# Cross-attention over eight batches: where two low-part subtractions and the transfers of the row statistics stand

## The chip, the cores and the metric

The kernel runs on one core of a Trainium2 chip. The metric is the device time of one execution in microseconds (us). Before the change it is 1995.17 us, the median of three runs (1994.71 to 1997.11). Engines are called TensorE (PE in the profile; PEld is its weight loading), VectorE (DVE), ScalarE (ACT), GpSimd (POOL) and SyncE (SP, whose DMA queue is SPq).

## The reference

For x and ctx of shape (8, 512, 1024), float32, 16 heads of 64:

```
a = layer_norm(ctx) * gamma + beta            # over the last axis
Q = x @ Wq.T;  K = a @ Wk.T;  V = a @ Wv.T    # split into 16 heads
S = Q K^T / 8, masked;  P = softmax(S)
y = x + tanh(gate) * (P V) @ Wo.T
```

## The kernel before

**Numbers in two parts.** Every float32 operand of a product is kept as a high part, rounded to the matmul's type, and a low part, the value minus the high part. A projection is then three products per block of 128 input features: high by high, low data by high weights, high data by low weights (L498, L500, L502). `x_hi`/`x_lo` and `a_hi`/`a_lo` hold a whole batch's x and normalised context, as eight blocks `i` of 128 x 512. `a_low` makes one block of `a_lo` from `cx` (the normalised context) and `a_hi`.

**Loops.** Work is cut into 64 bodies, number k = 8 b + j: batch b, pair of heads j (0 to 7, the "number" of a body in its batch). In body k TensorE computes the scores of pair k in two halves h, the values of the half before (`values`, L445 and L446, from `p_hi` and `p_lo`), the output projection of pair k - 2 (`out_step`, L451 to L455), and, as filler between these, 72 products of the Q, K and V projections of pair k + 1. Q is done first, then K, then V. The filler's pieces are set by `FILL`. The last body of a batch (j = 7, kind "switch") projects the first pair of the next batch, so it needs the next batch's `a_lo`, block by block; its filler has nine products more ahead of the second `values` of its second half.

**Softmax.** VectorE takes maxima and subtracts them, ScalarE takes exponentials and rounds (`p_hi`), GpSimd makes `p_lo` (L1183), adds up keys (`key_sums`, L1187 and L1189) and scales the output (`o_scale`, L1194, writes `r_b`). VectorE reduces the sums (`column_sums`, L899), SyncE sends them to HBM and back (`exchange_sums`, L248 and L252), VectorE inverts them. VectorE also makes the low part of Q (`q_low`, L921, two a body); the V projection overwrites the bank that the second of them reads, and waits for it.

**The next context.** In batches 1 to 6 the next batch's context is loaded by rows for the statistics, then again in turned form (`ctxT`, L266). Mean and deviation are one number per row, held one per partition. To use them on the turned form they go to HBM (`rows_out`: four DMAs of 128 numbers each, L275) and come back spread over all partitions (`rows_in`: two DMAs, L281), once for rows 0 to 255 ("pair 0") and once for 256 to 511 ("pair 1"). GpSimd then adds the mean and scales (`turned`, steps "centre" and "scale", L1215), in an order written in `TURNED_NORM`: centre 0 and scale 0 in the first half of body 3, centre 1 in its second half, scale 1 and centre 2 in the first half of body 4, and so on.

**What sets the order.** Every engine works through its own instructions in the written order, and waits at semaphores. SyncE issues all DMAs, into one queue. Its order in bodies 3 and 4 is: WV, sums out and in, rows in, ctxT (body 3), x, WQ, WK, WO, rows out of the next pair (bodies 2 and 3). WQ is used from the next body's start, WO from about its ninth us. In the switch body VectorE makes `a_lo` blocks 6 and 7 (`later_low`, L964) between accumulating and the first qt; GpSimd makes blocks 0 to 5 (L1225) ahead of its first `p_lo`.

Of the kernel before, what the change touches and what calls it, by code (L numbers as in the profile page):

```python
# [11 lines left out]
ALU = mybir.AluOpType  # L12
# [36 lines left out]


TURNED_LOADS = {2: 0, 3: 1}

LATER_LOW = range(6, KT)
ROWS_OUT, ROWS_IN = {2: 0, 3: 1}, {3: 0, 4: 1}
TURNED_NORM = {(3, 0): (("centre", 0), ("scale", 0)), (3, 1): (("centre", 1),), (4, 0): (("scale", 1), ("centre", 2)),
               (4, 1): (("scale", 2), ("centre", 3)), (5, 0): (("scale", 3),)}

# [5 lines left out]
def xattn_kernel(nc, xT, ctx, ctxT, mask, wts, gamma, beta, gate, yT, kept_hi, kept_lo, sums, rows):  # L63
    es = ExitStack()
    with es:
# [112 lines left out]
            return xlp_done, b * KT + (KT // 2 + i + 1)  # L178

        def a_low_is(b, i):  # L180
            if b == -1:
                return alv_done, i + 1
            if i in LATER_LOW:
                return alv_done, KT + b * len(LATER_LOW) + LATER_LOW.index(i) + 1
            return alp_done, b * (KT - len(LATER_LOW)) + i + 1

        def out_split(k):

# [19 lines left out]
        def _(sp):  # L208
# [44 lines left out]
                                 sums[:, g // 2].rearrange("(c j) b -> j c b", c=4)).then_inc(rx_done, 16)  # L253

            def load_ctx(b, i):
                sp.wait_ge(alv_done, KT + b * len(LATER_LOW))
                sp.nop(nofuse=True)
                ge(sp, alp_done, b * (KT - len(LATER_LOW)))
                sp.nop(nofuse=True)
                sp.dma_start(cx[:, i], ctx[bass.ds(b + 1, 1), i * P:(i + 1) * P].rearrange("a p d -> p (a d)")  # L260
                             ).then_inc(ctx_ld[i], 16)
# [3 lines left out]
                for s in (2 * pair, 2 * pair + 1):  # L265
                    sp.dma_start(cx[:, s], ctxT[b + 1, s]).then_inc(turned_ld[pair], 16)  # L266

            def rows_out(b, pair):
                sp.wait_ge(rstd_done, b * 2 + 3 + pair)
                sp.wait_ge(z_done, b * TB + TB)  # L270
                n = 2 * (b - 1) + pair
                ge(sp, row_in, n * 32)
                for s in (2 * pair, 2 * pair + 1):
                    for c, one in enumerate((nmean, rstd)):
                        sp.dma_start(rows[c, s].rearrange("(p o) -> p o", o=1), one[:, s:s + 1]).then_inc(row_out, 16)  # L275

            def rows_in(b, pair):
                n = 2 * (b - 1) + pair
                sp.wait_ge(row_out, n * 64 + 64)
                for c, one in enumerate((mean_row, rstd_row)):  # L280
                    sp.dma_start(one[:, pair * 2 * P:(pair + 1) * 2 * P],  # L281
                                 rows[c:c + 1, 2 * pair:2 * pair + 2].rearrange("o s p -> o (s p)").to_broadcast((P, 2 * P))
                                 ).then_inc(row_in, 16)
# [52 lines left out]
            def batch(b):  # L336
                for j in range(PAIRS):
                    k = b * PAIRS + j
                    if k == PAIRS:
                        m = NUMBER[WO, PAIRS - 1]  # L340
                        sp.dma_start(w_raw[:, m % 2], wts[WO][PAIRS - 1]).then_inc(w_ld[m % 2], 16)
                        keep_split(m - 1)
                    if k == PAIRS + 1:
                        keep_split(NUMBER[WO, PAIRS - 1])
                    load_kept(WV, (j + 1) % PAIRS, k)
                    exchange_sums(k - 1)
                    if j in ROWS_IN:
                        rows_in(b, ROWS_IN[j])
                    if j == 0:
                        next_mask(b)  # L350
                    for s in CTX_LOADS[1].get(j, ()):
                        load_ctx(b, s)
                    if j in TURNED_LOADS:
                        load_turned(b, TURNED_LOADS[j])
                    if 2 <= j <= 5:
                        load_x(b, j - 2)
                    load_kept(WQ, (j + 2) % PAIRS, k)
                    load_kept(WK, (j + 2) % PAIRS, k)
                    if k == PAIRS + 1:
                        sp.wait_ge(w_out[WO], 32 * PAIRS)  # L360
                    if k > PAIRS:
                        load_kept(WO, (j - 1) % PAIRS, k)
                    if j == 1:
                        store_y(b - 1, k)
                    if j in ROWS_OUT:
                        rows_out(b, ROWS_OUT[j])

            def last_batch():
                b = B - 1
# [498 lines left out]
        def _(dve):  # L868
# [90 lines left out]
                    dve.wait_ge(ahv_done, len([n for n in range(i + 1) if n not in FIRST_HIGH]))  # L959
                dve.tensor_tensor(blocks(a_lo[:, i]), at(i), f32(blocks(a_hi[:, i])), ALU.subtract).then_inc(alv_done, 1)  # L960

            def later_low(b, i):
                dve.wait_ge(ah_done, b * KT + (len(FIRST_HIGH) + i + 1))
                dve.tensor_tensor(blocks(a_lo[:, i]), at(i), f32(blocks(a_hi[:, i])), ALU.subtract).then_inc(alv_done, 1)  # L964

            def mask_factor(b, parity):
                dve.wait_ge(mask_ld, b * 16 + 32)
                dve.nop(nofuse=True)
# [30 lines left out]
            def body(k, b, j, kind):  # L999
                begun = not (isinstance(k, int) and k == 0)  # L1000
                stats = {} if b == B - 1 else ROW_STATS[b > 0]
                block_maxima(k, 0, 0)
                block_maxima(k, 0, 1)
                group_maxima(k, 0)
                if b == 0 and j == 6:
                    norm_quarter(NORM[j, 0])
                key_maxima(k, 0)
                spread_maxima(k, 0)
                if k < 2:
                    v_low(k)  # L1010
                subtract(k, 0, 0)
                subtract(k, 0, 1)
                if b == 0 and j == 5:
                    norm_quarter(NORM[j, 0])
                if kind == "prepare":
                    accumulate(k, 0, 0, 0, 0, b % 2)
                if k >= 2:
                    v_low(k)
                if begun:
                    o_add(k - 1, 1)  # L1020
                    column_sums(k - 1, 1)
                if kind == "prepare":
                    accumulate(k, 0, 1, 1, 0, b % 2)
                else:
                    accumulate_both(k, b, j, 0, kind)
                if kind == "switch":
                    for i in LATER_LOW:
                        later_low(b, i)
                for i in stats.get((j, 0), ()):
                    row_stats(b, i)  # L1030
                if stats and (j, 0) in MOMENTS[b > 0]:
                    row_moments(b, MOMENTS[b > 0][j, 0])
                if stats and j == MASK_BODY[b > 0]:
                    mask_factor(b, (b + 1) % 2)
                q_low(k, 0)
                block_maxima(k, 1, 0)
                block_maxima(k, 1, 1)
                group_maxima(k, 1)
                key_maxima(k, 1)
                q_low(k, 1)  # L1040
                spread_maxima(k, 1)
                subtract(k, 1, 0)
                subtract(k, 1, 1)
                if b == 0 and (j, 1) in NORM:
                    norm_quarter(NORM[j, 1])
                if begun:
                    inverse_sums(k - 1)
                accumulate_both(k, b, j, 1, kind)
                k_low(k, 0)
                k_low(k, 1)  # L1050
                o_add(k, 0)
                column_sums(k, 0)
                for i in stats.get((j, 1), ()):
                    row_stats(b, i)
# [117 lines left out]
        def _(pool):  # L1172
# [55 lines left out]
            def body(k, b, j, kind):  # L1228
                begun = not (isinstance(k, int) and k == 0)
                split_w(b, WV, j + 1)  # L1230
                if kind in ("prepare", "ready"):
                    for i in range(3):
                        x_low(b, i, (b + 1) % 2)
                if kind == "switch":
                    for i in range(KT - len(LATER_LOW)):
                        a_low(b, i)
                p_low(k, 0, 0)
                p_low(k, 0, 1)
                key_sums(k, 0)
                if (j, 0) in MOMENTS[b > 0] and b < B - 1:  # L1240
                    deviations(b, MOMENTS[b > 0][j, 0])
                if 0 < b < B - 1:
                    for step, s in TURNED_NORM.get((j, 0), ()):
                        turned(step, b, s)
                split_w(b, WQ, j + 2)
                if kind in ("prepare", "ready"):
                    for i in range(3, KT):
                        x_low(b, i, (b + 1) % 2)
                split_w(b, WK, j + 2)
                if begun:  # L1250
                    o_scale(k - 1)
                p_low(k, 1, 0)
                p_low(k, 1, 1)
                if begun:
                    o_low(k - 1)
                split_w(*out_split(k + 1))
                key_sums(k, 1)
                if 0 < b < B - 1:
                    for step, s in TURNED_NORM.get((j, 1), ()):
                        turned(step, b, s)  # L1260
# [66 lines left out]
```

## Time and profile before

| | |
|---|---|
| runs | 1997.11, 1995.17, 1994.71 us |
| profiled execution | 1997.11 us, span 1995.2 us, granted clock 0.993 |
| busy share of the span | PE 97%, VectorE 82%, GpSimd 78%, ScalarE 64% |
| 16 DMA engines | 53.6% in the SyncE queue, 179 GB/s |
| chain that ended last | PE 78%, VectorE 10%, DMA 4%, ScalarE 4%, GpSimd 2% |

The table is an average over all 64 bodies. A body's length comes from the windows that are cut at its first score product (L425). "a <- b" is output and input of an instruction; a bracket at the end of a row gives the engine's idle time ahead of it and what ended that.

### The profile page before, as it was taken

The page shows a single profiled execution, that of the slowest core. Times are in us where ns is not written, and L with a number is a line of the kernel's source. Part 1 is how long each engine was busy: PE and PEld are TensorE (multiplying, and loading weights), DVE is VectorE, ACT ScalarE, POOL GpSimd, SP SyncE. Part 2 cuts the span into 40 slices and gives each one's busy share as a digit, 9 for nine tenths or more (in the row PEclk, how much of TensorE's full clock was granted, in tenths as well). Part 3 has the DMA queues.
Part 4 walks back from the last instruction along what each step waited for, and adds up shares of the span by engine and source line. Part 5 has one row for each costly group of instructions (what it writes and reads, how often), then busy time and mean ns, then how long its engine had stood idle before and what let it go on. Part 6 is the DMA issues. An engine that isn't in the chain of part 4 may idle for free.

```text
span 1995.2 us, 26143 instructions
## 1 busy us (share of the span) xinstructions
PE 1937.2 (97%) x8528; PEld 1574.9 (79%) x8528; DVE 1643.5 (82%) x2103; ACT 1286.7 (64%) x2375; POOL 1561.5 (78%) x837
## 2 busy tenths in 40 slices
PE   7899999999999999999999999999999999999997
PEld 5787778778788887887878787888878888788886
DVE  7688778878788888888888888888888888878878
ACT  5777766658656585565855667665676567756554
POOL 3999996689867996778976889668886689866664
PEclk9999999999999999999999999999999999999999
DMA  7567646664366544574356753466434774435422
GB/s 265 200 233 248 209 142 242 196 160 170 102 248 198 171 156 145 199 229 157 135 178 215 187 184 125 169 241 168 177 129 151 249 191 146 150 128 191 157 101 107
DMA packets 150039, 356.67 MB, mean 179 GB/s; under 512 B 63504, under 2 KB 67600, under 8 KB 149008
## 3 DMA queue, kind: packets, MB, share of 16 engines
q1 hardware_dynamic: 149904, 354.99, 53.6%
q8 instruction: 70, 1.15, 0.2%
q14 instruction: 65, 0.53, 0.1%
HBM read 303.54 MB, written 51.39 MB: 178 GB/s over the span
## 4 chain that ended last, share of the span: by engine, by line
PE 78%; DVE 10%; DMA 4%; ACT 4%; POOL 2%; issue 1%; SPq 0%; POOLq 0%; DVEq 0%; ACTq 0%
PE pj L498 14%; PE pj L500 14%; PE pj L502 14%; PE sc L451 5%; PE sc L455 5%; PE sc L452 5%; PE sc L425 5%; PE sc L426 5%; PE pv L445 5%; PE pv L446 5%; DMA w_lo<-kept_lo 3%; DVE mq L871 3%; DVE xy L938 1%; DVE a_lo L964 1%; PE pj L434 1%
## 5 line engine op out<-in xcount | busy, mean ns | idle before, releaser
L1183 POOL TENSOR_TENSOR p_lo<-prob,p_hi 128x1024 fp32r<-128x1024 f32 x256 | 618.2, 2429 | 139.1 <-ACT p_hi L675 139.1
L498 PE MATMUL pj<-a_hi,w_hi 128*128 128x512 f32 x1024 | 402.8, 393 | 20.2 <-DVE qt L921 19.9
L502 PE MATMUL pj<-a_hi,w_lo 128*128 128x512 f32 x1024 | 401.5, 392 | 0.0
L500 PE MATMUL pj<-a_lo,w_hi 128*128 128x512 f32 x1024 | 400.9, 392 | 0.0
L871 DVE TRANSPOSE_TENSOR_REDUCE mq<-sc 128x32 f32<-128x1024 f32 x256 | 304.3, 1226 | 79.9 <-PE sc L426 79.1
L670 ACT ACTIVATE prob<-prob 128x1024 f32<-128x1024 f32 x256 | 271.5, 1061 | 101.1 <-DVE prob L893 100.7
L938 DVE SCALAR_TENSOR_TENSOR xy<-sc,tg_b,xy 128x1024 f32<-128x1024 f32 x244 | 305.6, 1272 | 22.8 <-PE sc L455 16.4
L893 DVE TENSOR_TENSOR prob<-sc,m_b 128x1024 f32<-128x1024 f32 x256 | 301.5, 1219 | 4.4
L1187 POOL TENSOR_TENSOR prob<-prob 128x1024 f32<-128x1024 f32 x126 | 301.8, 2396 | 0.0
L675 ACT CAST p_hi<-prob 128x1024 fp32r<-128x1024 f32 x256 | 269.5, 1053 | 3.8
L498 PEld LDWEIGHTS pj<-a_hi,w_hi 128*128 128x128 f32 x1024 | 192.9, 188 | 65.9 <-issue 23.5
L1194 POOL TENSOR_TENSOR r_b<-o,r_b 128x512 f32<-128x512 f32 x62 | 81.0, 1307 | 208.8 <-DVE r_b L910 208.8
L502 PEld LDWEIGHTS pj<-a_hi,w_lo 128*128 128x128 f32 x1024 | 193.1, 189 | 41.7
L500 PEld LDWEIGHTS pj<-a_lo,w_hi 128*128 128x128 f32 x1024 | 193.1, 189 | 41.0
L498 PE MATMUL pj<-x_hi,w_hi 128*128 128x512 f32 x512 | 207.7, 406 | 11.9 <-DVE x_lo L950 8.5
L681 ACT CAST qt<-pj 64x512 fp32r<-64x512 f32 x128 | 74.3, 580 | 222.7 <-PE sc L426 187.0
L445 PE MATMUL pv<-p_hi,v_st 128*128 128x512 f32 x512 | 201.7, 394 | 5.1 <-POOL p_lo L1183 4.8
L451 PE MATMUL sc<-o_hi,w_hi 128*128 128x512 f32 x494 | 197.4, 400 | 8.1 <-DMA w_lo<-kept_lo 6.3
L425 PE MATMUL sc<-qt,kt 128*128 128x512 f32 x512 | 200.3, 391 | 4.1 <-DVE prob L893 3.4
L500 PE MATMUL pj<-x_lo,w_hi 128*128 128x512 f32 x512 | 201.9, 394 | 0.0
L502 PE MATMUL pj<-x_hi,w_lo 128*128 128x512 f32 x512 | 201.9, 394 | 0.0
L446 PE MATMUL pv<-p_lo,v_st 128*128 128x512 f32 x512 | 201.0, 392 | 0.0
(130 smaller groups left out, 3747.3 us busy)
## 6 DMA issues: line engine op xcount, KB each, us to landing
w_hi<-kept_hi SPq DMA_DIRECT2D x224, 512.0 KB, 3.8
w_lo<-kept_lo SPq DMA_DIRECT2D x224, 512.0 KB, 5.0
xy<-in_xT SPq DMA_DIRECT2D x32, 512.0 KB, 6.0
cx<-in_ctx SPq DMA_DIRECT2D x32, 512.0 KB, 5.9
kept_hi<-w_hi SPq DMA_DIRECT2D x32, 512.0 KB, 5.4
kept_lo<-w_lo SPq DMA_DIRECT2D x32, 512.0 KB, 6.1
out_y<-xy SPq DMA_DIRECT2D x7, 2048.0 KB, 9.8
cx<-in_ctxT SPq DMA_DIRECT2D x24, 512.0 KB, 5.3
```

The lines of the kernel that those rows point to most:

```text
L425: pe.matmul(sc[:, s], kt[:, h, 0, cols], qt[:, h, 0], start=True, stop=False)
L445: pe.matmul(pv[h][:, 0], w, p_hi[:, s], start=s == 0, stop=False)
L446: mm = pe.matmul(pv[h][:, 0], w, p_lo[:, s], start=False, stop=s == TB - 1)
L451: pe.matmul(dst, w_hi[:, slot, cols], hi, start=first, stop=False)
L498: pe.matmul(dst, w_hi[:, w, cols], s_hi[:, i], start=i == 0, stop=False)
L500: pe.matmul(dst, w_hi[:, w, cols], s_lo[:, i], start=False, stop=False)
L502: mm = pe.matmul(dst, w_lo[:, w, cols], s_hi[:, i], start=False, stop=i == KT - 1)
L871: dve.tensor_reduce(out=mq[:, 2 * i:2 * i + 2], in_=sc[:, 2 * i:2 * i + 2].rearrange("p s (b j) -> p s b j", j=32), op=ALU.max, axis=mybir ...
L893: dve.tensor_tensor(prob[:, h, 2 * i:2 * i + 2], sc[:, 2 * i:2 * i + 2], m_b[:].rearrange("p (o t) -> p o t", o=1).to_broadcast((P, 2, T)) ...
L938: dve.scalar_tensor_tensor(out=y, in0=sc[:, 2 * where:2 * where + 2], scalar=tg_b[:, bass.ds(parity, 1)], in1=y, op0=ALU.mult, op1=ALU.add ...
L1183: pool.tensor_tensor(p_lo[:, 2 * i:2 * i + 2], prob[:, h, 2 * i:2 * i + 2], f32(p_hi[:, 2 * i:2 * i + 2]), ALU.subtract).then_inc(pl_done, 1)
L1187: pool.tensor_tensor(prob[:, h, 0:2], prob[:, h, 0:2], prob[:, h, 2:4], ALU.add).then_inc(sum_done, 1)
```

## The change

Two things move. First, the two `a_lo` blocks 6 and 7 of the seven switch bodies go from VectorE (`later_low`) to GpSimd, between its two `p_lo` of the first half. Second, rows out and rows in are one step (`spread_rows`), in bodies 3 and 4, behind the exchange of the sums: four DMAs out, a wait until all have landed, two DMAs in. The semaphores' counts follow.

```diff
-LATER_LOW = range(6, KT)
-ROWS_OUT, ROWS_IN = {2: 0, 3: 1}, {3: 0, 4: 1}
+SPREAD_ROWS = {3: 0, 4: 1}
...
         def a_low_is(b, i):
-            if b == -1:
-                return alv_done, i + 1
-            if i in LATER_LOW:
-                return alv_done, KT + b * len(LATER_LOW) + LATER_LOW.index(i) + 1
-            return alp_done, b * (KT - len(LATER_LOW)) + i + 1
+            return (alv_done, i + 1) if b == -1 else (alp_done, b * KT + i + 1)
...
             def load_ctx(b, i):
-                sp.wait_ge(alv_done, KT + b * len(LATER_LOW))
+                sp.wait_ge(alv_done, KT)
                 sp.nop(nofuse=True)
-                ge(sp, alp_done, b * (KT - len(LATER_LOW)))
+                ge(sp, alp_done, b * KT)
...
-            def rows_out(b, pair):
+            def spread_rows(b, pair):
                 sp.wait_ge(rstd_done, b * 2 + 3 + pair)
                 sp.wait_ge(z_done, b * TB + TB)
                 n = 2 * (b - 1) + pair
...
                 for s in (2 * pair, 2 * pair + 1):
                     for c, one in enumerate((nmean, rstd)):
                         sp.dma_start(rows[c, s].rearrange("(p o) -> p o", o=1), one[:, s:s + 1]).then_inc(row_out, 16)
-
-            def rows_in(b, pair):
-                n = 2 * (b - 1) + pair
                 sp.wait_ge(row_out, n * 64 + 64)
...
                     exchange_sums(k - 1)
-                    if j in ROWS_IN:
-                        rows_in(b, ROWS_IN[j])
+                    if j in SPREAD_ROWS:
+                        spread_rows(b, SPREAD_ROWS[j])
...
                         store_y(b - 1, k)
-                    if j in ROWS_OUT:
-                        rows_out(b, ROWS_OUT[j])
...
-                if kind == "switch":
-                    for i in LATER_LOW:
-                        later_low(b, i)
...
                 if kind == "switch":
-                    for i in range(KT - len(LATER_LOW)):
+                    for i in range(6):
                         a_low(b, i)
                 p_low(k, 0, 0)
+                if kind == "switch":
+                    a_low(b, 6)
+                    a_low(b, 7)
                 p_low(k, 0, 1)
```

SyncE from the end of body 2 to body 3's loads, in batch 1. First as it stands before (`rows<-nmean` and `rows<-rstd` are rows out, `w_raw<-rows` is rows in):

```order
L275 DMA rows<-nmean 128x1
L275 DMA rows<-rstd 128x1
L275 DMA rows<-nmean 128x1
L275 DMA rows<-rstd 128x1
L235 DMA w_hi<-kept_hi 128x1024
L236 DMA w_lo<-kept_lo 128x1024
L248 DMA sums<-rq 128x32
L252 DMA r_four<-sums 32x4x16 x4
L281 DMA w_raw<-rows 128x256 x2
L266 DMA cx<-in_ctxT 128x1024 x2
L288 DMA xy<-in_xT 128x1024
L235 DMA w_hi<-kept_hi 128x1024
```

And with the change:

```order
L229 DMA w_hi<-kept_hi 128x1024
L230 DMA w_lo<-kept_lo 128x1024
L242 DMA sums<-rq 128x32
L246 DMA r_four<-sums 32x4x16 x4
L269 DMA rows<-nmean 128x1
L269 DMA rows<-rstd 128x1
L269 DMA rows<-nmean 128x1
L269 DMA rows<-rstd 128x1
L272 DMA w_raw<-rows 128x256 x2
L260 DMA cx<-in_ctxT 128x1024 x2
L279 DMA xy<-in_xT 128x1024
L229 DMA w_hi<-kept_hi 128x1024
```

Rows out has moved from ahead of WV and the sums to directly ahead of rows in, so that nothing is issued between the two.

GpSimd in the switch body of batch 1, before (from the last `key_sums` of the body ahead to the first of this one):

```order
L1187 TENSOR_TENSOR prob<-prob 128x1024
L1189 TENSOR_TENSOR prob<-prob 128x512
L1225 TENSOR_TENSOR a_lo<-cx,a_hi 128x512 x6
L1183 TENSOR_TENSOR p_lo<-prob,p_hi 128x1024 x2
L1187 TENSOR_TENSOR prob<-prob 128x1024
```

And with the change:

```order
L1169 TENSOR_TENSOR prob<-prob 128x1024
L1171 TENSOR_TENSOR prob<-prob 128x512
L1207 TENSOR_TENSOR a_lo<-cx,a_hi 128x512 x6
L1165 TENSOR_TENSOR p_lo<-prob,p_hi 128x1024
L1207 TENSOR_TENSOR a_lo<-cx,a_hi 128x512 x2
L1165 TENSOR_TENSOR p_lo<-prob,p_hi 128x1024
L1169 TENSOR_TENSOR prob<-prob 128x1024
```

Two more `a_lo` stand between the two `p_lo`.

VectorE in the same body, before:

```order
L938 SCALAR_TENSOR_TENSOR xy<-sc,tg_b,xy 128x1024 x2
L964 TENSOR_TENSOR a_lo<-cx,a_hi 128x512 x2
L921 TENSOR_TENSOR qt<-pj,qt 64x512
L871 TENSOR_REDUCE mq<-sc 128x32 x2
L877 TENSOR_REDUCE m_four<-mq 128x16
L883 TENSOR_REDUCE m_all<-m_four 32x16
L921 TENSOR_TENSOR qt<-pj,qt 64x512
```

And with the change:

```order
L927 SCALAR_TENSOR_TENSOR xy<-sc,tg_b,xy 128x1024 x2
L910 TENSOR_TENSOR qt<-pj,qt 64x512
L860 TENSOR_REDUCE mq<-sc 128x32 x2
L866 TENSOR_REDUCE m_four<-mq 128x16
L872 TENSOR_REDUCE m_all<-m_four 32x16
L910 TENSOR_TENSOR qt<-pj,qt 64x512
```

The two `a_lo` ahead of the first qt are gone. TensorE's and ScalarE's instructions stay in their order.

## Rows read from the trace of the kernel before

**Rows 1.** Windows of six ordinary bodies, 560.03 to 738.24 us; the sum row, busy us by engine.
```profile
sum 178.21, PE 178.21 PEld 145.83 DVE 150.50 ACT 116.04 POOL 145.61; mean PE 29.70 PEld 24.30 DVE 25.08 ACT 19.34 POOL 24.27
```

**Rows 2.** Windows of the switch bodies of batches 1 to 6; the sum row.
```profile
sum 205.67, PE 189.01 PEld 150.90 DVE 167.68 ACT 141.60 POOL 169.91; mean PE 31.50 PEld 25.15 DVE 27.95 ACT 23.60 POOL 28.32
```

**Rows 3.** Windows of bodies 11, 12, 28, 35, 44 and 52; the sum row.
```profile
sum 187.37, PE 181.07 PEld 146.75 DVE 153.35 ACT 106.62 POOL 158.23; mean PE 30.18 PEld 24.46 DVE 25.56 ACT 17.77 POOL 26.37
```

**Rows 4.** List of waits: total us, times, longest.
```profile
PE pj L498 <- DVE qt L921: 19.9, 9, 2.8
...
PE sc L451 <- DMA w_lo<-kept_lo: 6.3, 5, 2.0
```

**Rows 5.** Timeline, VectorE, switch body of batch 1: start, us, instruction.
```profile
510.31 4.09 DVE L964 TENSOR_TENSOR a_lo<-cx,a_hi 128x512 fp32r<-128x512 f32 x2
...
518.65 0.69 DVE L921 TENSOR_TENSOR qt<-pj,qt 64x512 fp32r<-64x512 f32 x1
```

**Rows 6.** Timeline, TensorE, the same body: last score product, first V product.
```profile
512.49 0.39 PE L426 MATMUL sc<-qt,kt 128*128 128x512 f32 x1
...
519.50 0.55 PE L498 MATMUL pj<-a_hi,w_hi 128*128 128x512 f32 x1 [2.76 <-DVE qt L921]
```

**Rows 7.** Window behind that wait: length, busy us by engine, granted clock, DMA.
```profile
519.50:523.20 3.70, 3.70 (x9) 2.90 (x10) 3.60 (x6) 1.27 (x2) 0.82 (x1) 0.54 0.39 156
```

**Rows 8.** Timeline of an ordinary body, 11: last score product, second qt.
```profile
389.85 0.39 PE L426 MATMUL sc<-qt,kt 128*128 128x512 f32 x1
...
393.13 0.69 DVE L921 TENSOR_TENSOR qt<-pj,qt 64x512 fp32r<-64x512 f32 x1
```

**Rows 9.** Timeline, GpSimd, switch body of batch 1.
```profile
503.47 7.58 POOL L1225 TENSOR_TENSOR a_lo<-cx,a_hi 128x512 fp32r<-128x512 f32 x6
511.01 5.66 POOL L1183 TENSOR_TENSOR p_lo<-prob,p_hi 128x1024 fp32r<-128x1024 f32 x2
```

**Rows 10.** DMA view, us to landing of transfers issued at 1587.96, 1590.75, 646.07, 647.96, 1609.88.
```profile
w_lo<-kept_lo SPq DMA_DIRECT2D x1, 512.0 KB, 5.6
rows<-rstd SPq DMA_DIRECT2D x1, 0.5 KB, 11.6
w_lo<-kept_lo SPq DMA_DIRECT2D x1, 512.0 KB, 6.7
rows<-rstd SPq DMA_DIRECT2D x1, 0.5 KB, 10.3
w_lo<-kept_lo SPq DMA_DIRECT2D x1, 512.0 KB, 8.7
```

**Rows 11.** Line 248, sums out, 63 times.
```profile
DMA to landing us min/median/max: 1.4/1.4/4.0
```

**Rows 12.** Timeline, SyncE's queue, bodies 3 and 4 of batch 6.
```profile
1606.95 0.90 SPq L281 DMA_DIRECT2D w_raw<-rows  x2
...
1632.12 0.32 SPq L248 DMA_DIRECT2D sums<-rq  x1
...
1635.37 0.90 SPq L281 DMA_DIRECT2D w_raw<-rows  x2
```

**Rows 13.** Timeline, GpSimd, the same two bodies.
```profile
1612.13 4.90 POOL L1215 TENSOR_TENSOR cx<-cx,w_raw 128x1024 f32<-128x1024 f32 x2 [1.72 <-DMA w_raw<-rows]
...
1618.24 4.77 POOL L1183 TENSOR_TENSOR p_lo<-prob,p_hi 128x1024 fp32r<-128x1024 f32 x2
...
1626.68 1.29 POOL L1189 TENSOR_TENSOR prob<-prob 128x512 f32<-128x512 f32 x1
```

**Rows 14.** Timeline, TensorE: body 4's start and its two uses of p_lo.
```profile
1620.70 0.39 PE L425 MATMUL sc<-qt,kt 128*128 128x512 f32 x1
...
1623.65 0.39 PE L445 MATMUL pv<-p_hi,v_st 128*128 128x512 f32 x1
...
1625.46 0.39 PE L445 MATMUL pv<-p_hi,v_st 128*128 128x512 f32 x1
```

**Rows 15.** Timeline, VectorE: column sum in body 4 of batch 6.
```profile
1631.28 0.71 DVE L899 TRANSPOSE_TENSOR_REDUCE rq<-prob 128x16 f32<-128x512 f32 x1
```

More of the change, by code:

```diff
@@ L960, in a_low @@
                 dve.tensor_tensor(blocks(a_lo[:, i]), at(i), f32(blocks(a_hi[:, i])), ALU.subtract).then_inc(alv_done, 1)
-            def later_low(b, i):
-                dve.wait_ge(ah_done, b * KT + (len(FIRST_HIGH) + i + 1))
-                dve.tensor_tensor(blocks(a_lo[:, i]), at(i), f32(blocks(a_hi[:, i])), ALU.subtract).then_inc(alv_done, 1)
             def mask_factor(b, parity):
```

## The prediction

> **What bounds the kernel now.** I first cut the trace at the start of each body (its first score product on TensorE) and read the windows. An ordinary body lasts 29.70 us and TensorE is busy in all of it: six sum to 178.21 us, with 178.21 of PE [rows 1]. So TensorE bounds the kernel, and a change can only give back what its idle stretches hold, or open new ones. Two kinds of body are longer. The switch bodies (the last of a batch) of batches 1 to 6 sum to 205.67 us, 27.5 over six ordinary ones [rows 2]; six bodies of number 3 or 4 sum to 187.37, 9.2 over [rows 3]. The list of waits names both: TensorE waited 19.9 us for qt of VectorE, up to 2.8 at a time, and 6.3 us for the weights `w_lo<-kept_lo`, five times [rows 4].
>
> Then I read one of each closely. In batch 1's switch body VectorE spends 4.09 us on two `a_lo` blocks, and the second qt subtraction starts only at 518.65 [rows 5]; TensorE's V projection has waited 2.76 us for it when it starts at 519.50 [rows 6]. The wait has an aftermath: in the 3.70 us behind it the granted clock is 0.54 of full speed, near the 1.2 GHz level and not at the 2.4 of the other stretches [rows 7], which loses 3.70 x 0.46 = 1.7 us more. For the low weights the cause is what is issued 0.5 us behind them: four `rows` transfers of 0.5 KB, the last of which lands 10.3 to 11.6 us after its issue [rows 10].
>
> **Part 1: two a_lo blocks leave VectorE, in seven switch bodies.** In an ordinary body the second qt starts at 393.13, 3.28 us after the last score product at 389.85 [rows 8]. In the switch body that product is at 512.49 [rows 6], so without the 4.09 us qt starts at 515.77 and ends 0.69 later, 516.46. The V projection is reached at 519.50 - 2.76 = 516.74: the wait goes, and the slow clock with it. That is worth up to 27.5 us, no more, since TensorE fills an ordinary body.
>
> Late next is GpSimd. Its p_lo pair starts at 511.01, straight behind six `a_lo` of 7.58 us, 1.26 each [rows 9]. One p_lo of 2.39 (half of a pair of 4.77, [rows 13]), two `a_lo`, one p_lo: the ends are 513.4, 515.9 and 518.3. TensorE wants block 7 three products of 0.23 us ahead of the V projection, 516.05, and the second p_lo six products behind its start, 518.1. With a hop of a semaphore in each I take 0.7 us for both (0 to 1.5). Six bodies: 27.5 - 4.2 = 23.3 gained. In batch 0's body TensorE doesn't wait for qt, and GpSimd gets 2.5 us more to do: I take 0.9 lost (0 to 2.5, near the 0.7 of the others). Part 1 is -22.4 us (-15 to -27).
>
> Here the Trainium skill is weighed. Beside VectorE's `a_lo` the p_lo pair took 5.66 us, not 4.77 [rows 9, 13]. The "GPSIMD Engine Reference" (Specifications) has GpSimd share its SBUF interfaces with VectorE and contend with VectorE instructions that have two SBUF inputs. By that the 0.9 us go with the change, as the trace's 4.77 suggests; were the long p_lo GpSimd's own, six bodies would lose up to 0.9 each, 5 us.
>
> **Part 2: the output weights' low half.** Today the four `rows` go 0.5 us behind it; after the change they go behind the exchange of sums, when it has long landed. The 9.2 us go (0 to -9.2). I take all of it, because the ordinary bodies, with the same loads and no `rows` near, show no such wait.
>
> **Part 3: rows out and rows in at one place.** In bodies 3 and 4 of batches 1 to 6, 12 times, SyncE now issues the four `rows` behind the exchange of sums, waits until all have landed, and only then issues `rows` in. Queued behind on SyncE: the ctxT and x loads, WQ and WK for the next body, WO. Queued on GpSimd: centre steps, then r_b and both p_lo, which TensorE needs.
>
> Worked out in batch 6: body 4 starts at 1620.70 [rows 14], body 3 29.70 earlier, at 1591.00. In body 4 sums go out at 1632.12 and SyncE is through at 1635.37, 14.67 after the start [rows 12]; in body 3 that is at 1606.95 today, as sums crawl behind `rows`, which ends. So the first `rows` goes at 1605.67.
> How long until the last has landed, X? In one group the last lands at 1590.75 + 11.6 = 1602.35, 8.8 after the low weights ahead (1587.96 + 5.6); in the quickest it is 647.96 + 10.3 = 658.26 against 646.07 + 6.7 = 652.77, 5.5 [rows 10]. These 5.5 to 8.8 the four need once they are at the head of the queues; I take the middle, 7.2, and 1.4 for the way of a transfer through empty queues, from sums [rows 11]: X = 8.6, with 6.9 and 10.2 as near bounds. The fourth goes 1.4 after the first (two issues take 0.90, [rows 12]), so the far bounds are 1.4 + 1.4 = 2.8 from below, with a landing like that of sums, and 1.4 + 11.6 = 13 from above, with today's.
> From the issue of `rows` in to centre's start it is 1612.13 - 1606.95 = 5.18 [rows 12, 13]. So centre starts at 1605.67 + 8.6 + 5.18 = 1619.45, 7.3 late. GpSimd runs back to back from there (p_lo starts 6.11 after centre, halves of 2.39): the halves end at 1627.95 and 1630.33, and TensorE wants them at 1623.65 and 1625.46 [rows 13, 14]. A wait of 4.3 and one of 0.6: 4.9. WQ's low half, issued at 1609.88, landed after 8.7 [rows 10]; 7.3 later is 1625.9, wanted 1.1 ahead of p_lo: 3.4, inside the 4.3 and not on top.
> Body 4: TensorE is 4.9 late. GpSimd's key sums end 5.0 after p_lo (1627.97 against 1623.01 today), at 1635.3; 0.7 on VectorE for the column sum [rows 15], 3.25 for the exchange: `rows` at 1639.3. Plus 8.6 and 5.18: 1653.0. One centre of 2.4, then r_b and p_lo, 3.7: 1659.1, where TensorE wants it at 1623.65 + 29.7 + 4.9 + 0.7 = 1658.95; the second half is 0.8 late. I take 1.0.
> For the slow clock after such a wait I add 0.7 of the 1.7, since TensorE waits for p_lo in part of it. Together 6.6 per batch, 39.6 in all. Each us of X moves it by 6 to 12.
>
> **Sum.** -22.4 - 9.2 + 39.6 = +8.0. The profiled execution took 1997.11, its span 1995.2 and 1.9 around it: 2005.1. It was the slowest of the three runs shown; from their median, 1995.17, it is 2003.2. I predict 2003 us.
>
> **Rivals.**
> (A) `rows` land quickly in empty queues. Today they always have weights ahead and behind. With X = 4.3 or less p_lo is in time and nothing of part 3 is left: -31.6, 1964; with X = 6.5 it is 2.9 per batch: 1981. Against it: the weights around them lose some 7 us only where `rows` are, so these are what is slow. For it: nowhere are `rows` alone.
> The Trainium skill's "DMA: Bandwidth & Descriptors" (Latency and other measured facts) speaks for it: reaching HBM takes 0.2 us on average and 2 us at high load, and with less load the fixed cost is smaller. By that X is 3 to 4 us and the time 1964.
> (B) Both bodies lose in full: X over 10, and the wait for WQ adds to that for p_lo. Then 4.9 + 1.6 + 1.7 in body 3 and 3.0 in body 4, 11 per batch: 66 - 31.6 = +34, 2029. It decides from where SyncE's blocked loads land over 4 us past TensorE's need.
> (C) The switch gain turns into a wait for GpSimd (block 7 or p_lo 2 us late): part 1 is only -10, the time 2015.
>
> **Chances.** Forecast (X 7.6 to 10, 1994 to 2018) 0.45; A 0.28; B 0.18; C 0.09. About 4 us (0.2%) can't be told from no change. Break-even is X near 7.8. Faster 0.33, same 0.13, slower 0.54. Range 1970 to 2028.
>
> **What would show it.** Right: switch bodies of 29.7 to 30.6 us without a wait for qt; behind body 3 of batches 1 to 6 a wait of 4 to 5 us for WQ's weights or p_lo; `rows` landing 6 to 9 us after issue; centre starting near 28.5 us into body 3. Wrong: landings under 5 us (A), over 10 us lost per batch in bodies 4 and 5 (B), a wait for a_lo or p_lo over 1 us in the switch bodies (C).

## The result, and the profile after

The changed kernel takes 2042.35 us, the median of four runs (2040.28 to 2044.86); the kernel before took 1994.94 on the same chip (1991.62 to 1997.11). The ratio is 1.024, with a 95% interval of 1.0221 to 1.0259: slower by 47 us. The prediction had the direction, and it had the landing of the rows as what holds up SyncE's queue. It missed which late arrival TensorE pays for, the slow clock behind it and so the size: 2003 us was forecast, with 2028 as the end of the range.

The page and the chain of waits of the changed kernel. In the chain, DMA has gone from 4% to 12% and GpSimd from 2% to 12%:

```profile
span 2041.2 us, 26143 instructions
PE 1956.4 (96%) x8528; PEld 1583.0 (78%) x8528; DVE 1617.1 (79%) x2089; ACT 1287.7 (63%) x2375; POOL 1570.1 (77%) x851
PE 55%; POOL 12%; DMA 12%; DVE 11%; ACT 4%; SPq 3%; issue 3%; POOLq 0%; DVEq 0%; ACTq 0%
```

The sum rows of the windows, six bodies each, batches 1 to 6: bodies 3, bodies 4, bodies 5, switch bodies.

```profile
sum 178.19, PE 178.19 PEld 145.82 DVE 151.78 ACT 107.76 POOL 94.27; mean PE 29.70 PEld 24.30 DVE 25.30 ACT 17.96 POOL 15.71
sum 228.75, PE 194.13 PEld 155.11 DVE 150.71 ACT 106.62 POOL 173.43; mean PE 32.36 PEld 25.85 DVE 25.12 ACT 17.77 POOL 28.91
sum 205.34, PE 190.23 PEld 150.91 DVE 148.37 ACT 106.64 POOL 196.02; mean PE 31.71 PEld 25.15 DVE 24.73 ACT 17.77 POOL 32.67
sum 182.93, PE 181.74 PEld 145.38 DVE 143.35 ACT 141.58 POOL 178.33; mean PE 30.29 PEld 24.23 DVE 23.89 ACT 23.60 POOL 29.72
```

Six ordinary bodies are 178.2 us [rows 1]. The switch bodies came down from 205.67 [rows 2] to 182.93, a gain of 22.7. The bodies of [rows 3] are gone from the list, 9.2. Bodies 4 lose 228.75 - 178.2 = 50.6, bodies 5 lose 27.1, together 77.7. The balance is -22.7 - 9.2 + 77.7 = +45.8, and the spans of the two profiled executions differ by 2041.2 - 1995.2 = 46.0: nothing else is in it.

The list of waits (total us, times, longest), to be held against [rows 4]:

```profile
PE pj L487 <- DMA w_lo<-kept_lo: 47.4, 12, 6.5
PE pv L434 <- POOL p_lo L1165: 5.5, 8, 1.7
PE pj L487 <- DVE qt L910: 3.6, 3, 1.6
POOL cx L1197 <- DMA w_raw<-rows: 116.9, 12, 12.5
```

TensorE's wait for qt fell from 19.9 to 3.6. New are 12 waits for WQ's low half, in bodies 4 (4.98 to 6.54 us each, 34.6 in all) and bodies 5 (1.13 to 2.60, 12.8 in all). GpSimd's wait for the rows is 9.7 us a time, yet TensorE hardly waits for `p_lo`.

One of the twelve, body 3 into body 4 of batch 6 (1629.21 and 1658.90 are their starts). SyncE's queue, then GpSimd, then the landings of the four low halves issued from 1658.20 on, then TensorE: start, us, instruction, and in brackets the idle time ahead.

```profile
1643.95 0.36 SPq L269 DMA_DIRECT2D rows<-nmean  x1
...
1645.31 0.43 SPq L269 DMA_DIRECT2D rows<-rstd  x1
1652.38 3.80 SPq L272 DMA_DIRECT2D w_raw<-rows  x2
1656.22 0.91 SPq L260 DMA_DIRECT2D cx<-in_ctxT  x2
...
1658.20 0.58 SPq L230 DMA_DIRECT2D w_lo<-kept_lo  x1
...
1660.56 4.76 POOL L1197 TENSOR_TENSOR cx<-cx,w_raw 128x1024 f32<-128x1024 f32 x2 [11.93 <-DMA w_raw<-rows]
...
1666.49 4.68 POOL L1165 TENSOR_TENSOR p_lo<-prob,p_hi 128x1024 fp32r<-128x1024 f32 x2
...
DMA to landing us min/median/max: 8.8/10.7/12.9
...
1660.49 0.39 PE L415 MATMUL sc<-qt,kt 128*128 128x512 f32 x1
1667.06 0.79 PE L487 MATMUL pj<-x_hi,w_hi 128*128 128x512 f32 x1 [6.18 <-DMA w_lo<-kept_lo]
...
1669.36 0.63 PE L434 MATMUL pv<-p_hi,v_st 128*128 128x512 f32 x1
```

The rows go out at 1643.95 and the last has landed at 1652.38, 8.43 us later; meanwhile SyncE issues nothing. Rows in, ctxT, x and WQ follow. WQ's low half is issued 28.99 us into body 3, against 1609.88 - 1591.00 = 18.88 before, and lands 8.8 us later (the least of the four landings shown); TensorE wanted it at 1660.7 and gets it at 1667.06. `p_lo` (its first half) is ready by 1668.8, 7.0 us after the 1661.85 at which TensorE would have wanted it, but TensorE itself comes only at 1669.36. So two late arrivals lie side by side: TensorE pays for the first of them, then works at half speed, and by then the second is there. Windows behind the wait, and from the first row's issue to the last landing (length, busy us by engine, granted clock, DMA share, GB/s):

```profile
1667.06:1673.20 6.14, 6.14 (x15) 4.75 (x15) 4.56 (x8) 1.34 (x7) 6.14 (x4) 0.50 1.00 402
1643.95:1652.38 8.43, 8.43 (x39) 6.90 (x38) 7.13 (x12) 3.74 (x12) 4.50 (x4) 1.00 0.06 2
```

For 6.14 us the granted clock is 0.50, the 1.2 GHz level: 3.1 us lost on top of the 6.18, 9.3 of the 9.4 by which the body is long (39.06 - 29.70). The second row shows that the 16 DMA engines were busy for 6% while everything waited for four transfers of 0.5 KB.

### The profile page after: what moved, and what is told of

Same layout as the page of the kernel before. It is cut to its first block, busy times and chain, and to the rows that moved or that the text cites. A ratio compares the mean times of both kernels' runs of the same rounds, so it can differ in the third digit from the quotient of the medians.

```text
span 2041.2 us, 26143 instructions
## 1 busy us (share of the span) xinstructions
PE 1956.4 (96%) x8528; PEld 1583.0 (78%) x8528; DVE 1617.1 (79%) x2089; ACT 1287.7 (63%) x2375; POOL 1570.1 (77%) x851
## 3 DMA queue, kind: packets, MB, share of 16 engines
q1 hardware_dynamic: 149904, 354.99, 50.6%
## 4 chain that ended last, share of the span: by engine, by line
PE 55%; POOL 12%; DMA 12%; DVE 11%; ACT 4%; SPq 3%; issue 3%; POOLq 0%; DVEq 0%; ACTq 0%
PE pj L487 10%; PE pj L489 10%; PE pj L491 10%; DMA rows<-rstd 5%; PE pv L434 4%; PE sc L440 4%; PE sc L444 4%; PE sc L441 4%; POOL a_lo L1207 3%; PE pv L435 3%; POOL p_lo L1165 3%; PE sc L414 3%; PE sc L415 3%; DVE mq L860 3%; DMA w_raw<-rows 2%
## 5 line engine op out<-in xcount | busy, mean ns | idle before, releaser
L1165 POOL TENSOR_TENSOR p_lo<-prob,p_hi 128x1024 fp32r<-128x1024 f32 x256 | 612.0, 2405 | 121.5 <-ACT p_hi L664 121.5
L487 PE MATMUL pj<-x_hi,w_hi 128*128 128x512 f32 x512 | 214.4, 419 | 59.3 <-DMA w_lo<-kept_lo 47.4
L434 PE MATMUL pv<-p_hi,v_st 128*128 128x512 f32 x512 | 207.3, 405 | 5.8 <-POOL p_lo L1165 5.5
L489 PE MATMUL pj<-x_lo,w_hi 128*128 128x512 f32 x512 | 206.9, 404 | 0.0
L491 PE MATMUL pj<-x_hi,w_lo 128*128 128x512 f32 x512 | 206.2, 403 | 0.0
L1197 POOL TENSOR_TENSOR cx<-cx,w_raw 128x1024 f32<-128x1024 f32 x48 | 114.6, 2394 | 117.4 <-DMA w_raw<-rows 116.9
```

The lines of the kernel that those rows point to most:

```text
L434: pe.matmul(pv[h][:, 0], w, p_hi[:, s], start=s == 0, stop=False)
L487: pe.matmul(dst, w_hi[:, w, cols], s_hi[:, i], start=i == 0, stop=False)
L489: pe.matmul(dst, w_hi[:, w, cols], s_lo[:, i], start=False, stop=False)
L491: mm = pe.matmul(dst, w_lo[:, w, cols], s_hi[:, i], start=False, stop=i == KT - 1)
L1165: pool.tensor_tensor(p_lo[:, 2 * i:2 * i + 2], prob[:, h, 2 * i:2 * i + 2], f32(p_hi[:, 2 * i:2 * i + 2]), ALU.subtract).then_inc(pl_done, 1)
```

## The experiments

A ratio is to the kernel before in the same comparison. Body losses are sums over batches 1 to 6, over 29.70 us a body; the changed kernel's are 50.6 (bodies 4) and 27.1 (bodies 5).

### The two halves apart

The changed kernel with `rows_out` and `rows_in` where they were (the rest of the edit splits `spread_rows` again):

```diff
-SPREAD_ROWS = {3: 0, 4: 1}
+ROWS_OUT, ROWS_IN = {2: 0, 3: 1}, {3: 0, 4: 1}
...
```

> The a_lo part alone (rows out and rows in as in the kernel before). Theory T, the parts add up and stand in different bodies: the switch bodies go from 33.0-35.9 to 30.5 us, 22.7 us gained in all, about 1972 us; the waits of TensorE for w_lo of the output weights (6 us) stay. Rival U, the a_lo part costs something in other bodies and so explains part of the loss: above 1985 us.

Measured: 1967.72 us, ratio 0.9883 (0.9869 to 0.9898), span 1966.1. The sum row of its switch bodies:

```profile
sum 183.05, PE 181.68 PEld 145.39 DVE 143.39 ACT 141.65 POOL 178.48; mean PE 30.28 PEld 24.23 DVE 23.90 ACT 23.61 POOL 29.75
```

183.05, as in the changed kernel. The loss of the bodies of [rows 3], 9.2 in the kernel before, is 1.7 here (bodies 28, 35 and 44), though the rows still stand behind WO's load. So moving the rows could earn only 1.7 in that run, not 9.2. Most of the rest belongs to the one execution of [rows 3]: in this comparison the medians differ by 24.0, of which 22.6 are the switch bodies', so the kernel before lost some 3 us in those bodies (an estimate, 1.4 + 1.7), and its medians in the later comparisons, 1994.35 and 1998.43 against 1991.74 here, show how it varies. Whether some of it went with the late switch bodies stays open. The other half alone is the kernel before with `spread_rows`:

```diff
-ROWS_OUT, ROWS_IN = {2: 0, 3: 1}, {3: 0, 4: 1}
+SPREAD_ROWS = {3: 0, 4: 1}
...
```

> The merged rows step alone (a_lo blocks 6 and 7 still on VectorE). T: bodies 4 and 5 of batches 1 to 6 lose 77.7 us over ordinary ones and 9.2 us of w_lo waits go, +68.5, about 2063 us. U: the loss needs both parts together, then under 2045 us.

Measured: 2055.27 us, ratio 1.0317 (1.03 to 1.0335), where 2063 was expected. Bodies 4 lose 44.1, bodies 5 25.9, together 70.0, where the changed kernel loses 77.7. So the rows step loses nearly as much by itself, and the loss is in the rows; the 7.7 us between the two are not explained.

### The same two steps, the rows ahead of the exchange

```diff
                     load_kept(WV, (j + 1) % PAIRS, k)
+                    if j in ROWS_AT:
+                        rows_out(b, ROWS_AT[j])
                     exchange_sums(k - 1)
-                    if j in SPREAD_ROWS:
-                        spread_rows(b, SPREAD_ROWS[j])
+                    if j in ROWS_AT:
+                        rows_in(b, ROWS_AT[j])
...
```

> The changed kernel, but rows out stand behind WV and ahead of the exchange of sums in bodies 3 and 4 and rows in behind it, so the landing runs while SyncE waits for the sums anyway. T (what costs is the landing during which SyncE and GpSimd stand still): no wait for WQ or p_lo, no wait for output weights, all 22.7 + 9.2 us gained, 1963 to 1967 us, sums landing in 3 to 5 us instead of 1.4. Rival V (the sums behind the rows become late and hold up r_b and GpSimd): 1985 us or more, a wait of GpSimd for r_b or cx that is longer than before.

Measured: 1965.87 us, ratio 0.9874 (0.9859 to 0.9889), the best of all, and better than both kernels. SyncE's queue in body 3 of batch 6 (start 1563.83), GpSimd's centre step there, the landings of all 48 rows transfers, and the sum row of its bodies 4:

```profile
1564.97 1.47 SPq L269 DMA_DIRECT2D rows<-nmean  x1
...
1567.43 0.43 SPq L269 DMA_DIRECT2D rows<-rstd  x1
1575.25 0.32 SPq L242 DMA_DIRECT2D sums<-rq  x1
...
1578.81 0.90 SPq L275 DMA_DIRECT2D w_raw<-rows  x2
...
1584.05 4.89 POOL L1202 TENSOR_TENSOR cx<-cx,w_raw 128x1024 f32<-128x1024 f32 x2 [0.82 <-DMA w_raw<-rows]
...
DMA to landing us min/median/max: 4.5/7.3/9.9
...
sum 178.20, PE 178.20 PEld 145.86 DVE 151.52 ACT 106.06 POOL 161.03; mean PE 29.70 PEld 24.31 DVE 25.25 ACT 17.68 POOL 26.84
```

The last of the four rows is issued at 1567.43. SyncE then waits for VectorE's sums in any case, until 1575.25, and the rows land meanwhile, as slow as ever (7.3 us in the median): the last is there 8.7 us behind its issue, at 1576.1, before the exchange is through. The sums, expected to land in 3 to 5 us behind them, took 1.7 us here and 1.4 to 3.2 in the twelve bodies. Rows in go straight behind the exchange, 15.0 us into the body where the changed kernel has 23.2, and every body is 29.7.

### Which late counts: WQ's load or GpSimd

WQ's load issued behind rows out but ahead of the wait and of rows in:

```diff
                     load_kept(WQ, (j + 2) % PAIRS, k)
+                    if j in ROWS_AT:
+                        rows_in(b, ROWS_AT[j])
...
```

> The changed kernel, but SyncE issues ctxT, x and WQ between rows out and rows in, so that WQ isn't held up by the landing. T2 (WQ and p_lo are late by nearly the same, so taking away one brings up the other): the wait for WQ goes and one of 6 to 8 us for p_lo stands in its place, 2030 to 2050 us. Rival W (the wait for WQ's weights is the loss): 1975 to 1990 us.

Measured: 2087.2 us, ratio 1.0481 (1.0466 to 1.0497), 37 us over the range expected. Its waits:

```profile
PE pv L439 <- POOL p_lo L1170: 78.2, 16, 7.8
PE pj L492 <- DMA w_lo<-kept_lo: 12.3, 6, 3.1
POOL cx L1202 <- DMA w_raw<-rows: 155.0, 12, 16.1
```

Rows in of bodies 3 are issued hardly later (10.0 us behind the first row in the mean, 9.7 in the changed kernel), but now the large loads are ahead of them: GpSimd's centre starts 9.1 to 10.5 us behind that issue, not 5.7 to 8.2. So GpSimd runs later still, and the wait came back larger as one for `p_lo`, 7.1 to 7.9 us in bodies 4 and 4.6 to 5.0 in bodies 5. The lateness of GpSimd, hidden in the changed kernel, is enough by itself to stop TensorE. The opposite cure moves GpSimd's steps behind `p_lo`:

```diff
-TURNED_NORM = {(3, 0): (("centre", 0), ("scale", 0)), (3, 1): (("centre", 1),), (4, 0): (("scale", 1), ("centre", 2)),
-               (4, 1): (("scale", 2), ("centre", 3)), (5, 0): (("scale", 3),)}
+TURNED_NORM = {(3, 1): (("centre", 0),), (4, 0): (("scale", 0), ("centre", 1)), (4, 1): (("scale", 1), ("centre", 2)),
+               (5, 0): (("scale", 2), ("centre", 3)), (5, 1): (("scale", 3),)}
```

> The changed kernel, but GpSimd's centre and scale steps stand half a body to a body later, so that it doesn't wait for rows in ahead of p_lo. T2: p_lo is in time, TensorE still waits 5 to 6.5 us and 1 to 2.6 us for WQ with the slow clock behind it, 2030 to 2042 us. Rival (GpSimd's lateness is the loss): 1990 us or less.

Measured: 2076.34 us, ratio 1.0412 (1.039 to 1.0434), a miss. Bodies 4 lose 44.2 and bodies 5 10.9, but bodies 6 now lose 55.3:

```profile
PE sc L440 <- DVE prob L882: 44.5, 10, 7.1
PE pj L487 <- DMA w_lo<-kept_lo: 37.8, 12, 5.8
```

The new wait comes from the edit: the last scale step in (5, 1) makes the normalised context late, and ScalarE and VectorE's maxima stand behind it in body 6. Both cures together, in the same form:

> Both together: WQ ahead of rows in, centre and scale later. T2: neither wait is left, 1963 to 1975 us. If the slow clock or the blocked SyncE queue cost something of its own: above 1985 us.

Measured: 2045.98 us, ratio 1.0261 (1.0239 to 1.0284), far over the 1963 to 1975 expected, again with 57.9 lost in bodies 6; bodies 4 lose 25.7, bodies 5 0.5. To get rid of the side effect, the last scale step was kept in (5, 0):

```diff
-               (5, 0): (("scale", 2), ("centre", 3)), (5, 1): (("scale", 3),)}
+               (5, 0): (("scale", 2), ("centre", 3), ("scale", 3))}
```

> The changed kernel with the centre and scale steps of GpSimd each moved one half body later, as in the run e5_centre_later, but with the last scale step kept in the first half of body 5 (e5 put it in the second half, and body 6 then lost 9 us on the stretch from z_done over ScalarE to VectorE's maxima). Theory W (what TensorE waits for first in body 4 is WQ's low half, which SyncE issues late): the waits for it of 4 to 5.8 us in body 4 stay as in e5, bodies 4 are 36 to 38 us (7.3 over 29.7), bodies 5 31 to 32, body 6 back at 29.7: 1966 + 6 x (7.3 + 1.8) = 2020 (2010 to 2030). Theory G (late GpSimd is what counts): bodies 4 and 5 at 29.7 to 32, 1966 to 1985. If body 6 still loses 9 us, the explanation of that loss by the last scale step is wrong.

Measured: 2045.05 us, ratio 1.0234 (1.0213 to 1.0256). Bodies 6 are back at 29.7, which confirms what was said of the scale step. Bodies 4 lose 54.0, bodies 5 24.6: 78.6, as the changed kernel's 77.7. The size expected, 2020, was a miss; but the waits show which late arrival TensorE pays for:

```profile
PE pj L487 <- DMA w_lo<-kept_lo: 53.9, 12, 7.1
PE pv L434 <- POOL p_lo L1165: 4.1, 4, 1.4
```

GpSimd's wait for the rows has left its list altogether, `p_lo` holds TensorE for 4.1 us in all (3.3 in the kernel with the rows ahead of the exchange, which loses nothing), and nothing is won. WQ's late loads by themselves make the whole loss, and the run with WQ's load ahead shows that GpSimd's lateness can do so too. Either is enough, so both must go. And with WQ's load ahead as well:

> As the run e6_both (WQ's load issued ahead of the wait for rows, and the centre steps a half body later), with the last scale step kept in the first half of body 5. Theory W and G together (the loss of the change needs both cures, and nothing else is in it): bodies 4 as in e6, 32.6 to 34.6 us, 4.3 over, bodies 5 at 30, body 6 at 29.7: 1966 + 6 x 4.6 = 1993 (1985 to 2002), faster than the kernel before only if body 4's remaining wait shrinks too. If body 6 still loses 9 us the time is 2045 again.

Measured: 2007.0 us, ratio 1.0042 (1.0026 to 1.0058), where 1993 was expected. Bodies 4 still lose 38.8, against 25.7 in the run with both cures before it; in bodies 3 WQ's low half lands 16.4 us behind its issue in the mean here and 15.2 there, and why stays open. SyncE's queue in batch 6, the landing of the WQ low half issued at 1620.22, the DMA share and GB/s in 40 slices of 0.365 us from 1616.4 on, and TensorE's list of waits:

```profile
1616.49 0.36 SPq L269 DMA_DIRECT2D rows<-nmean  x1
...
1618.32 0.90 SPq L260 DMA_DIRECT2D cx<-in_ctxT  x2
...
1620.22 0.73 SPq L230 DMA_DIRECT2D w_lo<-kept_lo  x1
1626.71 1.11 SPq L275 DMA_DIRECT2D w_raw<-rows  x2
...
w_lo<-kept_lo SPq DMA_DIRECT2D x1, 512.0 KB, 16.4
...
DMA  2130122000000770163242226248000825999998
GB/s 19 17 11 1 1 2 2 0 0 0 0 0 0 45 45 0 56 67 34 22 45 11 34 22 45 11 34 45 11 11 0 101 34 202 415 382 393 382 303 359
...
PE pj L492 <- DMA w_lo<-kept_lo: 23.9, 7, 4.6
```

ctxT, x and WQ are issued within 5 us behind the first row, and yet until rows in can go at 1626.71 no slice moves over 67 GB/s; full flow, 300 to 415 GB/s, begins 12 us behind the first row. An early place in the queue helps little to what stands behind the rows: in bodies 3 WQ's low half is issued 10.3 us earlier than in the run before, and lands 2.7 us earlier (20.7 us behind the first row in the mean, not 23.4).

### Why four transfers of 0.5 KB take so long

The transfers write 128 values of 4 bytes side by side. In the next four kernels their destination or size changes. Rows in stays in its place with the same size, but reads from ctx: these kernels leave out the statistics, so they show how long the transfers take and are no kernels to use. First, values 512 bytes apart:

```diff
-sp.dma_start(rows[c, s].rearrange("(p o) -> p o", o=1), one[:, s:s + 1]).then_inc(row_out, 16)
+sp.dma_start(rows[c, s, :, 0:1], one[:, s:s + 1], allow_slow_non_contiguous=True).then_inc(row_out, 16)
...
-    rows = nc.dram_tensor("rows", (2, TB, P), F32, kind="Internal").ap()
+    rows = nc.dram_tensor("rows", (2, TB, P, P), F32, kind="Internal").ap()
...
```

> The changed kernel with rows out written 512 bytes apart in HBM (still 4 bytes each, 128 per transfer), rows in read from ctx instead, so the statistics are left out. Theory S (writes of 4 bytes are slow because they fall on the same lines as their neighbours): all four land within 4 us of the first issue instead of 9.6, and the time falls below 1985 us. Rival (each 4-byte write is slow by itself): 9 to 10 us and 2042 us as now.

Measured: 1966.98 us (one run; before 1994.35). Second, 64 bytes of a constant tile per partition (`rows` of (2, TB, P, 16)):

```diff
-sp.dma_start(rows[c, s].rearrange("(p o) -> p o", o=1), one[:, s:s + 1]).then_inc(row_out, 16)
+sp.dma_start(rows[c, s], ident[:, 0:16]).then_inc(row_out, 16)
...
```

> The changed kernel with rows out as four transfers of 128 x 64 bytes of a constant tile, packed, rows in read from ctx, so the statistics are left out. Both S and the size rival expect a landing like that of sums, 1.4 to 2 us each, all four within 4 us of the first issue, no wait for WQ or p_lo, 1963 to 1970 us. If the landing stays at 9 us it is the number of writes and not their size.

Measured: 1967.17 us, one run. Then the 4-byte values 64 and 32 bytes apart, the last dimension of `rows` being 16 and 8:

> As the run e7_4_bytes_spaced (same 128 values of 4 bytes written per transfer, the reading back replaced by a read of the same size from ctx, so the second norm is not that of the reference), but with the written values 64 bytes apart instead of 512. If what makes the packed writes slow is that several of them fall into one stretch of 64 bytes, these land in 1.5 us as at 512 bytes, and the time is 1966 to 1970. If the stretch is larger (512 bytes), they land in 3 us or more.

> As e11_4_bytes_64_apart with 32 bytes between the written values, so that two share a stretch of 64 bytes (16 did in the packed form). If the number that share one decides, the landings lie between: 2 to 3 us. If any sharing costs in full, 5 us or more; if the stretch is 32 bytes or less, 1.5 us as before.

Measured: 1968.68 and 1966.83 us (before 2001.38), one run each. The landings of line 269 in the trace of the changed kernel:

```profile
DMA to landing us min/median/max: 5.6/6.7/9.6
```

At 512 bytes apart (64 bytes apart, and the 64 bytes per partition, have the same least and median, with 3.0 and 2.9 at most):

```profile
DMA to landing us min/median/max: 1.4/1.5/3.2
```

At 32 bytes apart:

```profile
DMA to landing us min/median/max: 1.4/1.7/3.2
```

Same number of values, same source, same queue, same place in the order: the distance of what they write differs, and 6.7 us become 1.5. From the first issue to the last landing the four take 8.4 to 11.5 us packed and 2.8 to 4.4 at 512 bytes apart. Where rows in reads from can't be the reason, as it is issued only when they have landed. At 32 bytes apart, two values in each 64 bytes, the 5 us or more of "any sharing costs in full" didn't come; between 4 and 32 bytes nothing was tried. What the DMA engines do meanwhile is in their share in tenths over 40 slices, and under it the packets, MB and share of the queue; the changed kernel from 1643.95 to 1652.37 (0.21 us a slice):

```profile
DMA  3121403021030000000000000000000000000000
q1 hardware_dynamic: 864, 0.02, 5.9%
```

and with the values 512 bytes apart, from 1610.02 to 1612.89 (0.07 us a slice):

```profile
DMA  3342000523015410001530000441000054000000
q1 hardware_dynamic: 864, 0.02, 17.2%
```

864 packets in both, and 5.9% of 16 x 8.42 us is 7.9 us of work, as is 17.2% of 16 x 2.87. The packets take no longer. Packed, they are through after 13 slices, 2.7 us, and then no packet is seen for 5.7 us until the landing is reported. So the time doesn't lie in the packets; that it lies where the written values arrive is the likely reading, and is not shown. The Trainium skill's "DMA: Bandwidth & Descriptors" (Specifications) has the engine do read-modify-write below 512 B. By that all the forms tried here have it; the runs show a landing after 1.5 us in three of them, so below 512 B alone is not what costs, and 5 us more where 4-byte values lie side by side. That such writes must wait for one another there would explain it, but is argued, not shown.

## Why the prediction missed, by its own steps

**Part 1, the two a_lo blocks (-22.4).** This held. The six bodies gave 22.7 against 23.3. Batch 0's body stayed at 33.26, so the 0.9 charged there didn't come. Rival C is out: 30.5 us a body, with no wait over 0.3 us for `a_lo`. The two `p_lo` of batch 1's switch body, now without VectorE's `a_lo` beside them:

```profile
518.51 2.39 POOL L1165 TENSOR_TENSOR p_lo<-prob,p_hi 128x1024 fp32r<-128x1024 f32 x1
...
523.35 2.40 POOL L1165 TENSOR_TENSOR p_lo<-prob,p_hi 128x1024 fp32r<-128x1024 f32 x1
```

Together they take 4.79 us, so the 0.9 us by which the pair was longer [rows 9] went with the change, as forecast.

**Part 2, WO's low half (-9.2).** The waits are gone from the trace, but the run with only the a_lo part lost just 1.7 there. The step took a figure of one execution, the slowest of three, for a property of the order of the issues.

**Part 3, the rows (+39.6 forecast, +77.7 measured).** This step failed: it let TensorE pay for a late `p_lo` (4.9 us in body 4, 1.0 in body 5) with the wait for WQ hidden inside, and 0.7 us of slow clock. Measured per batch are waits for WQ of 5.8 and 2.1 us, 0.4 for `p_lo` and 4.7 of slow clock. Its parts:

- *X, first issue to last landing.* 8.6 forecast; 8.4 to 11.5 measured, mean 9.6. The guess from landings with weights around was nearly right, and rival A wrong, for a reason that neither had: the rows' slowness isn't their neighbours', it is their own.
- *From rows in to what follows.* The WQ issue was put 2.93 us behind it (1609.88 - 1606.95); in bodies 3 it is 2.9 to 3.7 in four batches, and 5.3 and 5.8 where the second issue of rows in itself lasted 2.9 and 3.4 (batches 3 and 6). So WQ's low half, said to come 3.4 late, comes 5.0 to 6.5 late. Centre was put 5.18 us behind it; it is 5.7 to 8.2. So centre starts 30.4 to 31.9 us into body 3 and not near 28.5, and `p_lo` is 6.0 to 7.6 late where 4.3 was forecast.
- *"3.4, inside the 4.3 and not on top".* That the two lates overlap was right; which of them TensorE meets first and how long was not. It waits for WQ in full, and with the slow clock behind that wait `p_lo` has nothing left to add in body 4. The run with GpSimd's steps moved away shows it: 78.6 us lost, as before.
- *The slow clock.* 0.7 us per batch were taken. The window gives 3.1 us behind the wait of 6.18, and the rest of bodies 4 over their waits is 50.6 - 34.6 = 16.0, 2.7 a body in the mean. The argument that TensorE waits in part of the slow stretch was wrong: with WQ first, all of it is work (6.14 us busy in 6.14). It was priced from the aftermath of 2.76 us of waiting [rows 7], and the longer wait had the longer aftermath.
- *Body 5.* 1.0 forecast, 4.5 measured: a wait for WQ of 2.1 on average, which the step did not consider, some 0.4 for `p_lo`, and 2.0 of slow clock.

Per batch: 13.0 lost (forecast 6.6). The wait for WQ is 47.4 / 6 = 7.9. `p_lo` is 0.4, since its 5.5 in all stand against 3.3 in the version without loss (the rows ahead of the exchange). The slow clock is the rest, 4.7.

**Rivals.** B (both bodies lose in full) came nearest, at 11 per batch and 2029 us, and its sign, over 10 us lost per batch in bodies 4 and 5, was seen. But it kept `p_lo`'s 4.9 as the main term, which isn't what TensorE waited for, and its condition, X over 10, wasn't met in the mean. Its other mark was right: loads over 4 us late. A had the time of a kernel in which the rows land quickly, 1964, and the runs with spaced values give 1967 to 1969. The Trainium skill's "DMA: Bandwidth & Descriptors" (Latency and other measured facts), on which it rested, has the fixed cost shrink with less load. The spaced values agree (1.4 us at best, as the sums [rows 11]); packed ones land in 5.6 us at best with 6% on the DMA engines.

## What to carry to other kernels

Where a queue is issued in order, price a blocking wait by everything behind it, and ask which late arrival TensorE meets first; then add the slow clock behind the wait, here 3.1 us for a wait of 6.2. A transfer that writes 128 single 4-byte values side by side to HBM took 6.7 us and held up what was issued behind it; give it a stretch in which nobody waits. Values 32 bytes apart landed in 1.7 us, but no run here reads them back, so what that would cost is open. And a slow transfer is sometimes cured by order alone: the same rows, ahead of the exchange instead of behind it, cost nothing.

## What the runs showed of the hardware

- 128 values of 4 bytes, one from each partition, written to HBM: landing after 6.7 us side by side, 1.7 us at 32 bytes apart, 1.5 us at 64 and at 512. 64 bytes per partition, side by side, 1.5 us too. In the packed form packets are seen in the first 2.7 us of 8.4 only (one group of four).
- Large loads issued behind the packed rows in the same queue moved at most 67 GB/s until those had landed (batch 6): they landed after 12.0 us for ctxT and 16.4 us for WQ's low half, against 8.8 for WQ's low half issued after the landing.
- The granted clock was 0.50 for 6.14 us behind a wait of 6.18 us, with TensorE busy all the time.
